# Attention projections in plain fp32, an earlier and shorter warm-up, and a later load in a fused MoE, attention, MoE block

## The edit

The attention projections no longer split weights or inputs: ScalarE copies the transposed input out of its bank, and each 128 tokens take one plain fp32 product. The first warm-up set has 10 products of a buffer that VectorE fills with zeros (before: 9 of the identity that GpSimd makes), the second has 2 (before: 4). Sequence 1 is loaded after the second routed expert's gate and up weights. The table of orders and the durations that the plan is worked out from are new too; of them the lines that concern the start are shown.

```diff
-WARM_UP = (9, 4)
-WARM_MATMUL = (0.42, 0.215)
+WARM_UP = (10, 2)
+WARM_MATMUL = (0.43, 0.3)
 TURN = {
-    "logits": "4 30 183 220",
+    "logits": "5 32 186 213",
-    "split_first_hi": "1 2",
-    "split_gate_hi": "3",
-    "x_hi": "4 20 28 51 112 130",
+    "split_first_hi": "1 4",
+    "split_gate_hi": "2",
+    "x_hi": "3 20 109 129",
+    "keep_x": "26 50",
...
             for n in range(1, NE):
                 sp.dma_start(w_raw[:, ORDER[n], 0:2], experts[ORDER[n]][:, 0:2]).then_inc(w_loaded[n + 1], 16)
                 load_down(n - 1)
-                if n == 1:
+                if n == 2:
                     load_x(1)
...
-            def split_att_hi():
-                act.wait_ge(att_loaded, 16)
-                s.copy(wa_hi[:], wa_raw[:]).then_inc(wa_hi_done, 1)
-
+            def keep_x(l):
+                act.wait_ge(xT_done, l + 1)
+                if l > BATCH:
+                    act.wait_ge(proj_done, l - BATCH)
+                read_bank(s.copy(x_dims[:], ps_of("turn_x", l)[:, 0:SEQ]), "turn_x", l)
...
-            def ya_high(b):
+            def keep_ya(b):
                 act.wait_ge(yaT_done, b + 1)
-                s.copy(ya_hi[:], ps_of("turn_ya", b)[:, 0:SEQ]).then_inc(yahi_done, 1)
+                if b:
+                    act.wait_ge(wo_done, b)
+                read_bank(s.copy(ya_dims[:], ps_of("turn_ya", b)[:, 0:SEQ]), "turn_ya", b)
...
+            def fill_warm():
+                v.memset(x_lo[:, 1].bitcast(F32), 0.0).then_inc(warm_filled, 1)
...
-            def split_att_lo():
-                dve.wait_ge(wa_hi_done, 1)
-                v.tensor_tensor(wa_lo[:], wa_raw[:], wa_hi[:].bitcast(F32), ALU.subtract).then_inc(wa_lo_done, 1)
...
-            def ya_low(b):
-                dve.wait_ge(yahi_done, b + 1)
-                read_bank(v.tensor_tensor(ya_lo[:], ps_of("turn_ya", b)[:, 0:SEQ], ya_hi[:].bitcast(F32), ALU.subtract), "turn_ya", b)
-
...
-            pe.wait_ge(ident_made, 1)
 
             def warm_up(k):
 
 
+                if k == 0:
+                    pe.wait_ge(warm_filled, 1)
+                fill = ident_r[:] if k else x_lo[:, 1, 0:P]
                 for _ in range(WARM_UP[k]):
-                    t_.matmul(work_ps[-1][:].rearrange("p (n c) -> p n c", n=4), ident_r[:],
-                              ident_r[:].rearrange("p (n c) -> p n c", n=1).broadcast_to((P, 4, P)), start=True, stop=True)
+                    t_.matmul(work_ps[-1][:].rearrange("p (n c) -> p n c", n=4), fill,
+                              fill.rearrange("p (n c) -> p n c", n=1).broadcast_to((P, 4, P)), start=True, stop=True)
...
             def project(b):
                 l = BATCH + b
-                pe.wait_ge(wa_lo_done, 1)
-                pe.wait_ge(xhi_done, l + 1)
+                pe.wait_ge(att_loaded, 16)
+                bank_used(pe, "turn_x", l)
                 bank_free(pe, "project", b)
-                tile = [(ps_of("project", b)[:, j * QKV:(j + 1) * QKV], slice(j * P, (j + 1) * P)) for j in range(SUB)]
-                for j, (o, q) in enumerate(tile):
-                    t_.matmul(o, x_hi[:, l % 2, q], wa_hi[:, 0:QKV], start=j == 0, stop=False)
-                    t_.matmul(o, x_hi[:, l % 2, q], wa_lo[:, 0:QKV], start=False, stop=False)
-                bank_used(pe, "turn_x", l)
-                for j, (o, q) in enumerate(tile):
-                    ins = t_.matmul(o, x_lo[:, l % 2, q], wa_hi[:, 0:QKV], start=False, stop=j == SUB - 1)
+                for j in range(SUB):
+                    ins = t_.matmul(ps_of("project", b)[:, j * QKV:(j + 1) * QKV], x_dims[:, j * P:(j + 1) * P], wa_raw[:, 0:QKV],
+                                    start=True, stop=True)
                 ins.then_inc(proj_done, 1)
...
             def out_proj(b):
-                pe.wait_ge(yahi_done, b + 1)
+                pe.wait_ge(att_loaded, 16)
+                bank_used(pe, "turn_ya", b)
                 bank_free(pe, "out_proj", b)
-                tile = [(ps_of("out_proj", b)[:, j * P:(j + 1) * P], slice(j * P, (j + 1) * P)) for j in range(SUB)]
-                for j, (o, q) in enumerate(tile):
-                    t_.matmul(o, ya_hi[:, q], wa_hi[:, QKV:], start=j == 0, stop=False)
-                    t_.matmul(o, ya_hi[:, q], wa_lo[:, QKV:], start=False, stop=False)
-                bank_used(pe, "turn_ya", b)
-                for j, (o, q) in enumerate(tile):
-                    ins = t_.matmul(o, ya_lo[:, q], wa_hi[:, QKV:], start=False, stop=j == SUB - 1)
+                for j in range(SUB):
+                    ins = t_.matmul(ps_of("out_proj", b)[:, j * P:(j + 1) * P], ya_dims[:, j * P:(j + 1) * P], wa_raw[:, QKV:],
+                                    start=True, stop=True)
                 ins.then_inc(wo_done, 1)
```

More of the change, by code:

```diff
@@ L185 @@
     "tensor": {"turn_x": ".26", "logits": ".45", "gate_proj": ".705",
[L186 to L189, removed]
[3 rows of a table removed]
+               "up_proj": ".705", "down_proj": ".896", "last_down": ".448", "project": ".77", "turn_k": ".18", "turn_q": ".35",
+               "turn_m": ".24", "scores": ".232", "mix": ".238", "turn_v": ".36", "values": "1.43", "more_values": "1.43", "turn_o": ".4",
+               "turn_ya": ".2", "out_proj": ".448"},
+    "scalar": {"load_table": ".2", "split_hi": ".51", "split_first_hi": ".31", "split_gate_hi": ".1",
[3 rows of a table added]
                "moments": ".095 .066 .18", "normed": ".26p .258p", "x_lo": ".334", "join_two": ".101", "gate_max": ".1r", "less_max": ".09r",
@@ L209 @@
 SELF = 0.11
-HANDOVER = {("ya_lo", "out_proj"): -0.14, ("x_lo", "project"): -0.14, ("x_lo", "logits"): 0.08, ("x_lo", "gate_proj"): -0.17, ("stats", "moments"): 0.02, ("normed", "turn_x"): 0.19, ("compare", "lower"): 0.2, ("weights", "collect"): 0.2, ("collect", "collect"): 0.0, ("score_max", "row_max"): 0.2,
+HANDOVER = {("x_lo", "logits"): 0.08, ("x_lo", "gate_proj"): -0.17, ("stats", "moments"): 0.02, ("normed", "turn_x"): 0.19, ("compare", "lower"): 0.2, ("weights", "collect"): 0.2, ("collect", "collect"): 0.0, ("score_max", "row_max"): 0.2,
             ("newton", "scale_heads"): 0.18}
 TABLE_LOAD = 1.3
-LOADED = {"x": (3.1, 8.8), "small": 5.4, "expert": (5.0, 5.8, 7.1, 9.9, 11.4, 12.6, 14.0, 15.3, 16.7, 17.8), "att": 19.0}
+MODE_CHANGE = 0.1
+LOADED = {"x": (3.1, 10.3), "small": 5.4, "expert": (5.0, 5.8, 7.1, 9.3, 11.4, 12.6, 14.0, 15.3, 16.7, 17.8), "att": 19.0}
 def plan():
@@ L235, in plan @@
     step(G, "make_ident", at=0.6)
-    step(T, "warm_up", 0, after=[("make_ident",)])
+    step(V, "fill_warm", at=0.79)
+    step(T, "warm_up", 0, after=[("fill_warm",)])
     step(G, "make_ranks", after=[("make_ident",)])
@@ L248, in plan @@
         step(V, kind + "_lo", n, after=[(kind + "_hi", n)])
-    step(S, "split_att_hi", at=LOADED["att"])
-    step(V, "split_att_lo", after=[("split_att_hi",)])
     def norm(l, after, at=0.0):
@@ L259, in norm @@
             step(T, "warm_up", 1, after=[("turn_x", 0)])
+        if BATCH <= l < 2 * BATCH:
+            step(S, "keep_x", l, after=[("turn_x", l), ("project", l - BATCH - 1) if l > BATCH else None], frees_bank=("turn_x", l))
+            return
         step(S, "x_hi", l, after=[("turn_x", l)])
@@ L297, in attention @@
         last = lambda *key: key if b else None
-        step(T, "project", b, after=[("x_hi", l), ("x_lo", l), ("split_att_lo",)])
+        step(T, "project", b, after=[("keep_x", l)], at=LOADED["att"])
         step(S, "keep_qkv", b, after=[("project", b), last("scale_heads", b - 1), last("spread_v", b - 1)], frees_bank=("project", b))
@@ L341, in attention @@
         step(T, "turn_ya", b, after=[("combine", b)])
-        step(S, "ya_hi", b, after=[("turn_ya", b), last("out_proj", b - 1)])
-        step(V, "ya_lo", b, after=[("ya_hi", b)], frees_bank=("turn_ya", b))
-        step(T, "out_proj", b, after=[("ya_hi", b), ("ya_lo", b)])
+        step(S, "keep_ya", b, after=[("turn_ya", b), last("out_proj", b - 1)], frees_bank=("turn_ya", b))
+        step(T, "out_proj", b, after=[("keep_ya", b)])
         step(V, "add_att", b, after=[("out_proj", b)], frees_bank=("out_proj", b))
@@ L416, in plan @@
     order = {T: [], V: [], S: [], G: []}
-    table = None
+    table, by_columns = None, False
     unmet = {k: len(needs[k]) + (follows[k] is not None) for k in needs}
@@ L447, in plan @@
             table = new_table(k) or table
+            if e == T and (k[0] in ("values", "more_values")) != by_columns:
+                t += MODE_CHANGE
+                by_columns = not by_columns
         lasts, port = doing[e][1].pop(0)
@@ L514, in macaron @@
         wa_raw = sb("wa_raw", [P, QKV + DIM])
-        wa_hi, wa_lo = sb("wa_hi", [P, QKV + DIM], F32R), sb("wa_lo", [P, QKV + DIM], F32R)
         ident_r = sb("ident_r", [P, P], F32R)
@@ L556, in macaron @@
         rden = sb("rden", [P, 16, HPS])
-        ya_hi, ya_lo = sb("ya_hi", [P, SEQ], F32R), sb("ya_lo", [P, SEQ], F32R)
+        ya_dims, x_dims = sb("ya_dims", [P, SEQ]), sb("x_dims", [P, SEQ])
```

(25 more changed lines are left out.)

## The computation

```
# x: (16, 256, 128) fp32
x = x + 0.5 * ffn(layernorm(x))
x = x + attention(layernorm(x))
x = x + 0.5 * ffn(layernorm(x))

ffn(x):       # 8 experts of 128 -> 256 -> 128, top 2 by softmax, and a shared expert
    w = top2_weights(softmax(x @ gate_w))
    y = sum_e w[:, e] * ((silu(x @ w_gate[e]) * (x @ w_up[e])) @ w_down[e])
    return y + (silu(x @ ws_gate) * (x @ ws_up)) @ ws_down

attention(x): # 16 heads of 8, 4 key and value heads
    q, k, v, g = x @ Wq.T, x @ Wk.T, x @ Wv.T, x @ Wg.T
    v = v * sigmoid(g)
    q, k = rotary(rms_norm(q)) * gain, rotary(rms_norm(k))
    a1, a2 = causal attention of the first and of the second half of each head
    y = concat(a1 - lam * a2, a1 + lam * a2)
    return y @ Wo.T
```

## Where the time went without the edit

| | |
|---|---|
| time, median of 2 runs | 144.88 us (144.72 to 145.03) |
| time of the profiled execution | 145.03 us |
| its span | 143.3 us |
| TensorE matmul busy | 136.7 us, 95% |
| VectorE busy | 118.2 us, 82% |
| ScalarE busy | 80.5 us, 56% |
| GpSimd busy | 23.7 us, 17% |
| TensorE's share of the chain that ended last | 81% |
| granted clock of the cores | 0.999 to 1.000 |

### Its profile

The page is one execution under the profiler, slowest core; times in us unless marked ns, Lnnn a source line. Parts: engine busy times, 40 slices in busy tenths (PEclk is TensorE's granted clock), DMA queues, the critical chain, the costliest instruction groups (busy, mean ns, idle before and its releaser), DMA issues.

```text
span 143.3 us, 3261 instructions; the slowest of 8 cores (142.1 to 143.3 us)
## 1 busy us (share of the span) xinstructions
PE 136.7 (95%) x1145; PEld 122.3 (85%) x1145; DVE 118.2 (82%) x387; ACT 80.5 (56%) x160; POOL 23.7 (17%) x87
## 2 busy tenths in 40 slices
PE   5889999999999999879999999999999999999993
PEld 4589999998999999666569687666999999999992
DVE  1387899999999999999999998533988989579493
ACT  4147645124996744999999897994323145330310
POOL 3100188934400400140004000100000100000000
PEclk9999999999999999999999999999999999999999
DMA  3799800000000000000000000000000000001001
GB/s 78 163 259 328 278 20 0 2 5 0 0 0 7 0 2 0 5 0 0 0 0 5 2 0 0 5 0 0 5 0 0 2 0 5 2 0 41 0 0 37
DMA packets 4144, 4.48 MB, mean 31 GB/s; under 512 B 544, under 2 KB 3104, under 8 KB 4128
## 3 DMA queue, kind: packets, MB, share of 16 engines
q1 hardware_dynamic: 4128, 4.27, 10.7%
HBM read 4.01 MB, written 0.26 MB: 30 GB/s over the span
## 4 chain that ended last, share of the span: by engine, by line
PE 81%; DVE 6%; DMA 5%; SPq 2%; issue 2%; ACT 2%; POOL 1%
PE bank L1352 19%; PE bank L1465 6%; PE bank L1287 5%; PE bank L1324 5%; PE bank L1289 5%; PE bank L1288 5%; PE bank L1325 5%; PE bank L1329 5%; DMA w_raw<-in_experts_dram 5%; PE bank L1448 3%; PE bank L1452 3%; PE bank L1468 2%; PE bank L1449 2%; PE bank L1435 2%; DVE x_sb L1093 2%
## 5 line engine op out<-in xcount | busy, mean ns | idle before, releaser
L1352 PE MATMUL bank<-w_raw,hid 128*128 128x128 f32 x284 | 35.8, 276 | 0.0
L1352 PEld LDWEIGHTS bank<-w_raw,hid 128*128 128x128 f32 x284 | 33.7, 192 | 0.1
L1070 DVE TENSOR_TENSOR hid<-act_g,bank 128x512 f32<-128x512 f32 x36 | 24.2, 683 | 7.1 <-PE bank L1289 6.9
L827 ACT ACTIVATE act_g<-bank 128x512 f32<-128x512 f32 x27 | 16.1, 610 | 18.7 <-PE bank L1329 18.2
L1195 DVE TENSOR_REDUCE mx<-bank 128x4 f32<-128x512 f32 (+1 forms) x40 | 25.4, 683 | 0.5 <-PE bank L1435 0.2
L880 ACT ACTIVATE probs<-bank 128x512 f32<-128x512 f32 x48 | 25.0, 599 | 0.3 <-PE bank L1452 0.2
L1287 PE MATMUL bank<-x_hi,w_hi 128*128 128x256 f32 x72 | 21.1, 293 | 0.0
L1324 PE MATMUL bank<-x_hi,w_hi 128*128 128x256 f32 x72 | 19.7, 296 | 1.1 <-ACT x_hi L813 1.0
L1289 PE MATMUL bank<-x_lo,w_hi 128*128 128x256 f32 x72 | 20.2, 280 | 0.0
L1288 PE MATMUL bank<-x_hi,w_lo 128*128 128x256 f32 x72 | 20.2, 280 | 0.0
L1325 PE MATMUL bank<-x_hi,w_lo 128*128 128x256 f32 x72 | 18.5, 280 | 0.0
(11 more groups left out here) (165 smaller groups left out, 248.1 us busy)
## 6 DMA issues: line engine op xcount, KB each, us to landing
w_raw<-in_experts_dram SPq DMA_DIRECT2D x8, 256.0 KB, 7.0
w_raw<-in_experts_dram SPq DMA_DIRECT2D x11, 128.0 KB, 7.0
x_sb<-in_x_dram SPq DMA_DIRECT2D x2, 128.0 KB, 4.2
wa_raw<-in_att_w_dram SPq DMA_DIRECT2D x1, 176.0 KB, 6.9
out_dram<-x_sb SPq DMA_DIRECT2D x1, 128.0 KB, 2.1
out_dram<-x_sb SPq DMA_DIRECT2D x2, 64.0 KB, 1.6
small<-in_small_dram SPq DMA_DIRECT2D x1, 28.0 KB, 4.1
```

What stands on the lines that cost most here:

```text
L827: read_bank(s.activation(act_g[:, c % 3, :], ps_of("gate_proj", c)[:], ACT.Silu), "gate_proj", c)
L1070: read_bank(v.tensor_tensor(hid[:, c % 4, :], act_g[:, c % 3, :], ps_of("up_proj", c)[:], ALU.mult), "up_proj", c)
L1352: ins = t_.matmul(down_of(c, j), hid[:, c % 4, tokens], w_raw[:, e, 2, h * P:(h + 1) * P], start=h == 0, stop=h == 1)
```

## Measured

New time over old: 0.9864, so faster.

The changed kernel took 143.03 us (median of 7 runs, 142.75 to 143.16) against 144.93 us for the kernel before (6 runs). One further execution took 143.94 us, with one core about 1 us behind the others at full clock, and is not in the median. The ratio is 0.9864 with a 95% interval of 0.9851 to 0.9877, so it is faster by 1.9 us or 1.4%.

A forecast was written before the change was run, and what follows sets the result against it. TensorE was taken to bound the kernel, busy for 136.7 us of a 143.3 us span. From 144.9 us, 0.6 (start), 0.3 (projections) and 0.1 us (handovers) were subtracted, giving 143.9 us, range 142.9 to 144.8 us.

The forecast's parts named there:

- The new order elsewhere is neutral: Order of steps outside start and projections: taken as neutral, within half a microsecond.
- the limit was the one named: Start: the transfer of expert weights, which the chain follows until 10.82 us, is the next limit after the earlier first product.
- counted 0.6 us and not 1.1: Start: first expert product could start near 6.6 instead of 7.77 us, but only 0.6 us counted as gained.
- 0.6 us was estimated: Start: expert weights land an estimated 0.6 us sooner without sequence 1's 128 KB ahead of them.
- Two fp32 products of 224 columns: Input projection: two plain fp32 products take 0.78 us against 0.73 us for six split products, plus 0.05 us.
- 0.3 us of work and 0.1 us of handovers: Projections: 0.3 us less TensorE work for both sequences; one handover fewer ahead of each may give 0.1 to 0.2 us.
- The way to the slower side: First stretch: sequence 1's later arrival or a shorter warm-up stalls TensorE; with the new order losing a little, 145.4 us.

## Review

### Why the forecast was right in its range and too small in size

The forecast was 143.9 us, 1.0 us less than before; it came out 1.9 us less, 143.03 us, near the low end of the range of 142.9 to 144.8 us. That it still fell inside is in part luck: half of the gain came from a term that the forecast put at nothing.

**The main cause: the gain is spread over three parts, and the largest, about 1.0 us, is the new order of steps behind the start.** With fp32 projections, the new start and the old order behind it the kernel stood at a ratio of 0.9934; the changed kernel stands at 0.9864, and 0.70% of 144.9 us is 1.0 us. About half came from the order up to 75 us (0.9900 with the new order up to there) and half from that behind it; by the ratios the split is good to about 0.3 us, and the same products, compared in the traces, are 0.54 us ahead behind 75 us in the kernel with half of the new order. The other two parts make up 1.0 us together (0.9934). The projections are worth 0.5 us on the old start (144.21 and 143.88 us against 144.5 us) and 0.65 us on the new one (144.71 to 144.06 us), which leaves 0.3 to 0.5 us for the start.

**"The new order elsewhere is neutral" was the step that failed.** The forecast put it at nothing, within half a microsecond, and gave no reason; it was worth 1.0 us. TensorE being busy for 95% of the span does not exclude that: a record's duration also covers part of the time in which the next product is late. The largest piece shown is at 32 to 35 us. In the old order GpSimd copies 2 x 128x768 elements in the same 1.38 us in which VectorE normalises sequence 0 for the attention, and the normalisation takes 1.38 us; in the new order the copy comes earlier and the normalisation takes 0.61 us. TensorE, which transposes the result, then needs 0.39 instead of 0.92 us from the product ahead of the transposes to the product behind them, and that 0.5 us is nearly all that the order up to 75 us gained. (No run moved the copy alone; that it is the copy rests on the durations, which were the same in every core of the five kernels with the old order here.) The waits that the profile names would have misled here. They give 0.16 us at this place, and at 57 to 63 us they fall by 0.6 us in sum (0.38 us for xn gone, q from 0.8 to 0.2 us, 0.3 us for mx new), where the same products gained only 0.1 us.

Where the half microsecond behind 75 us comes from is only partly known. One piece stands in the traces: two of the eight value products, which address the array in strips of 32 columns, follow one another in the changed kernel. The timeline of TensorE there, changed kernel:

```profile
95.33 1.06 PE L1472 MATMUL bank<-probs,v 128*32 128x512 f32 x8
96.21 0.61 PE L1475 MATMUL bank<-probs,v 128*32 128x256 f32 x8
96.65 1.04 PE L1472 MATMUL bank<-probs,v 128*32 128x512 f32 x8
97.50 0.61 PE L1475 MATMUL bank<-probs,v 128*32 128x256 f32 x8
98.05 0.39 PE L1296 MATMUL bank<-x_hi,w_hi 128*128 128x256 f32 x1
```

From the second half of one to the next group are 0.44 us when values follow (96.21 to 96.65) and 0.55 us when another kind follows (97.50 to 98.05); going in costs about 0.1 us as well (95.12 to 95.33 us behind a product that is otherwise followed in 0.12 us). So leaving the mode once less is worth an estimated 0.2 us. The Trainium skill says the same, on the page "TensorEngine Tiling (Array Packing)", section "Key Properties": "Changing tiling mode (not just tile) drains the TensorE"; the trace agrees, with these 0.1 us on each side. The rest, about 0.3 us, stays open, as no kernel undid single steps there.

**The start: the early product came, most of its lead was lost, and the limit was the one named.** The forecast let x_hi go ahead of the second weight piece, counted 0.6 us and not 1.1, and named the arrival of the expert weights behind as the limit. The copy moved from 7.36 to 6.48 us and the first product from 7.77 to 6.93 us in the profiled cores. But 7.77 us was the latest of eight cores: the median moved from 7.23 to 6.57 us, and at the first down projection only 0.1 us is left of that in the median core (10.59 to 10.51 us) and 0.3 us in the slowest (11.14 to 10.81 us). What stops TensorE in between is the arrival of weights, in four of the eight cores, for 0.3 to 0.8 us. So the kind of limit was right and the piece wrong: it is the first routed expert's weights, which stand ahead of sequence 1 in both queues. The later load of sequence 1 moves the second one's. They landed 1.1 us sooner in the median core (10.2 to 9.1 us) where 0.6 us was estimated, but there was little to win: products that need them had started 0.1 to 0.2 us late in six of eight cores before, and in none of the changed kernel. With sequence 1 loaded early again the changed kernel's cores stayed 1.9 us below those of the kernel before in median span (140.4 against 142.3 us), as without that edit (140.7 against 142.6 us).

The forecast did not look at VectorE's order, without which the start is worth nothing: with all of the new start but that the kernel took 144.71 us, ratio 1.0018. The product with x_lo stood still for 0.5 us (7.34 to 7.87 us) behind the low part of the second weight piece, and the first down projection for 0.3 us behind the router's small steps.

**The projections: the price of the products right, the relief too small.** Two fp32 products of 224 columns were put at 0.78 us and measured 0.76 us. The Trainium skill counts four passes through the array for true fp32 ("FP8 and Floating Point Precision", section "TensorE Precision Notes"). The rows agree: 0.89 us for four fp32 products of 128 columns is 0.22 us each, nearly four times the 0.06 us that 128 columns take in an fp32r product of 256 columns at 0.12 us. The sum of 0.3 us of work and 0.1 us of handovers was forecast, and 0.5 to 0.65 us measured. On the new start the same products show where: the two output projections gave 0.2 us each, as forecast, and the first input projection cost 0.1 us. About 0.25 us more were gained at 57 to 58 us, ahead of an attention product, and 0.2 us stood already ahead of the first projection; what gave these two is not shown. VectorE's busy time fell by 2.8 us from the kernel before to the changed one (118.2 to 115.4 us), and little of that can have reached the time.

**The way to the slower side did not come.** In no core does the profile name a wait of TensorE for sequence 1's later arrival, and the shorter second warm-up set did not leave it slow: the products behind it follow at 0.11 to 0.12 us from the second on (7.13, 7.25, 7.36 us), at a granted clock of 1.00.

### What to carry to other kernels

When an early step is moved ahead on one engine, look at the orders of all engines that feed the same products: here a start 0.5 us earlier was lost to VectorE steps in front of x_lo and of the first hidden product. Read a start from all cores and not from the slowest alone, and find the transfer that comes next in the median core. A TensorE that is busy for 95% left 1 us for a new order to find; to see where, compare the start of the same product in two kernels, as the profile's named waits gave 0.16 us at the place where 0.5 us was won. To price a new order, join the old and new orders where both have done the same steps, and run both halves.

### What the runs showed of the hardware

- A VectorE normalisation of two 128x128 fp32 tiles took 1.38 us while GpSimd copied 2 x 128x768 fp32 in the same 1.38 us, and 0.61 us without the copy; the copy took 1.38 us either way. The two share no data. In the traces of the two kernels and of the six built from them all 80 records of this step that overlap with the copy are 0.63 to 0.82 us long, and the other 688 are 0.33 to 0.36 us. That the two engines share a path is argued from this and was not measured alone.
- The profile's granted clock is 1.00 from the first slice, yet the first warm-up products take 0.42 to 0.46 us each (9 in 3.78 us before, 10 in 4.63 us after). The four of the second set before took 1.18 us, 0.3 us each, and the two after 1.00 us, 0.5 us each. The clock row alone does not tell how fast TensorE runs in its first 5 us.
